# V's four spread loads moved behind the next step's context load, and eight places in DRAM for V rows

## The chip, the cores and the metric

The kernel runs on one core of a Trainium2 chip. The metric is device time in microseconds (us) of one execution, as the median of several runs.

## What is computed

Six residual layers over x of 64 sequences x 32 tokens x 256 features, all in float32, each on a layer norm of x:

```python
x = x + xattn0(ln(x), ctx, ctx, ...)   # softmax attention, 16 heads, first 32 rows of ctx (causal)
x = x + attn0(ln(x), ...)              # sign-flipped x as q, k, v; sigmoid scores, causal
x = x + ffn0(ln(x), ...)               # shared GEGLU + 12 experts, top 2
x = x + xattn1(ln(x), ctx, ...)        # below
x = x + attn1(ln(x), ...)              # rotary softmax attention, causal
x = x + ffn1(ln(x), ...)               # 8 experts, top 2, then a projection

# xattn1: each token picks one row of its 257 context rows, and attention runs over those rows
qp  = q @ Wq.T
idx = argmax(qp @ kv.T, axis=-1)
mem = take_along_axis(kv, idx)         # a gather of one 256-float row per token
mk, mv = split(mem @ Wkv.T, 2)
out = softmax(qh @ mk.T * scale) @ mv  # shared k and v for the 16 heads
return out @ Wc.T
```

## The kernel before, in words

The 2048 tokens are 16 tiles of 128 rows, four sequences each. The four attention layers are numbered k = 0 to 3 (xattn0, attn0, xattn1, attn1); k = 0, 1 run first, then the first expert block, then k = 2, 3, then the second expert block. Below, k = 2 is called the third layer and k = 1 the second.

Every engine has its own program, written out by hand, and semaphores between them. An attention layer is a software pipeline over steps `st`: in one step, tile `ta = st` gets its projections, `tb = st-1` its scores, `tv = st-2` its product with V, `to = st-3` its output projection, and `tf` (`st+1`, in the third layer `st+2`) its normalisation; the third layer has one more stage, `tc = st+1`, in which the row for each token is looked up. So V of tile t is made in step t and used in step t+2. Double-buffered tiles are chosen by the parity `u` of the step.

V is made as one row per token (VS), but its product needs it spread over a block-diagonal layout (VB). So V goes through DRAM: SyncE (SP) issues one DMA that stores VS to `v_rows` (L364, 136 KB), waits until that has landed (semaphore `vd`) and until the product that last read this half of VB is done (`o_ps`), and issues four loads of 34 KB from `v_rows` into VB (L368). `weigh_v` on PE (L1188) waits for them (`vb`).

At the head of its step SP prefetches the context: in the first layer CT, 128 KB (L356), in the third layer CXT, 1028 KB (L359), the 257 context rows of four sequences, transposed. Both are for tile `tf` and wait until the matmuls that last read the buffer are done. The first three CXT loads are issued ahead of the first V store, the other 13 one per step. The second and fourth layers have no such load.

In the third layer the looked-up rows come by a gather (MEM, 128 rows of 1 KB) that GpSimd (POOL) issues at L485: PE's context scores (L1207) go to VectorE (DVE), which finds the maximum and its place (L833, L835) and makes a row number (L838); POOL issues the gather; PE transposes MEM (L1058), does `weigh_v`, projects K (L1065); ScalarE (ACT) copies it out (L550), DVE spreads it (KB, L808), and behind that in DVE's order stands the next tile's look-up. In the same stage POOL issues two more gathers per tile, GY (L494, 128 rows of 1 KB each), which bring the first expert block's results for the combination into X (L721).

SP's order is what its program says: its DMAs start in that order on one queue, and a wait in front of one DMA holds all the later ones.

Of the kernel before, what the change touches and what calls it, by code (L numbers as in the profile page):

```python
# [14 lines left out]
F32 = mybir.dt.float32  # L15
# [10 lines left out]
P = 128  # L26
NT = B * T // P
BT = P // T
# [3 lines left out]
DV = H * VE  # L32
# [7 lines left out]
M1_TILES = (PAIRS + E1 * (P - 1)) // P  # L40
ROW_TILES = (PAIRS // P + E0, PAIRS // P + E1)
TAU = 1.5


def constants():
# [48 lines left out]
def build(nc, a, out):  # L94
    ctx = ExitStack()
    with ctx:
        def sb(name, shape, dt=F32):
            return ctx.enter_context(nc.sbuf_tensor(name, shape, dt))
# [4 lines left out]
        def new_sem(name):  # L103
            return ctx.enter_context(nc.semaphore(name))
# [3 lines left out]
        expert_rows = [nc.dram_tensor(f"expert_rows{m}", (n * P, D), F32).ap() for m, n in enumerate((M0_TILES, M1_TILES))]  # L108


        v_rows = nc.dram_tensor("v_rows", (2, P, DV), F32).ap()


        cst = sb("cst", [P, CONST.shape[1]])
# [10 lines left out]
        VS = sb("VS", [P, 2, 4, 4, VE])  # L125
        VB = sb("VB", [P, 2, BT, 4, 4 * VE])
# [94 lines left out]
        s = {n: [new_sem(f"s_{n}{i}") for i in range(2)] if n in PER else new_sem("s_" + n) for n in USES}  # L221

        def need(eng, sem, v):

            if not isinstance(v, int) or v > 0:
                eng.wait_ge(sem, v)

        def n_before(name, k):

            return NT * len([q for q in USES[name] if q < k])  # L230

        def wait(eng, name, k, count):

            need(eng, s[name], n_before(name, k) + count)

        def dma_count(name, k, at, d):

            return (n_before(name, k) // 2 + at.half(d) + 1) * PER[name]

        def wait_dma(eng, name, k, at, d):  # L240
            need(eng, s[name][at.par(d)], dma_count(name, k, at, d))
# [19 lines left out]
        def tiles_of(k, st):  # L261


            return (st + 2, st + 1, st, st - 1, st - 2, st - 3) if k == 2 else (st + 1, None, st, st - 1, st - 2, st - 3)
# [44 lines left out]
        def live(t, mid, n=NT):  # L309
            return t is not None and (mid or 0 <= t < n)  # L310
# [6 lines left out]
        def one(t):  # L317
            return bass.ds(t, 1)
# [12 lines left out]
        def _(sp):  # L331
# [11 lines left out]
            def ahead(v):  # L343


                return v if isinstance(v, int) else sp.to_reg(v)

            def attention_step(k, at):
                st, u, mid = at.st, at.u, at.mid
                tf, tc, ta, tb, tv, to = tiles_of(k, st)  # L350
                if live(ta, mid):
                    n_source, n_used = ahead(n_before("v_sb", k) + ta + 1), ahead(n_before("o_ps", k) + ta - 1)
                    n_stored, n_spread = ahead(dma_count("vd", k, at, 0)), ahead(dma_count("vb", k, at, -2))
                if k == 0 and live(tf, mid):
                    wait(sp, "v_ps", 0, tf - 1)
                    sp.dma_start(CT[:, 1 - u, :, :], a["ctx32"][:, one(tf), :, :]).then_inc(s["ctx"][at.par(1)], 16)  # L356
                if k == 2 and live(tf, mid):
                    wait(sp, "cs_ps", 2, tf - 1)
                    sp.dma_start(CXT[:, u, :, :, :], a["ctxT"][:, one(tf), :, :, :]).then_inc(s["cxt"][u], 16)  # L359
                if live(ta, mid):  # L360

                    need(sp, s["v_sb"], n_source)
                    need(sp, s["vb"][u], n_spread)
                    sp.dma_start(v_rows[u], VS[:, u, :, :, :]).then_inc(s["vd"][u], 16)  # L364
                    need(sp, s["vd"][u], n_stored)
                    need(sp, s["o_ps"], n_used)
                    for h in range(4):
                        sp.dma_start(VB[32 * h:32 * h + 32, u, :, h, :],  # L368
                                     v_rows[u].rearrange("(b k) (h e) -> h k b e", b=BT, h=4)[h]).then_inc(s["vb"][u], 16)

            def expert(m, t):

# [57 lines left out]
            for m in range(2):  # L430
                attention_pair(2 * m, attention_step)
                experts(m)
# [257 lines left out]
        def _(dve):  # L690
# [191 lines left out]
            def then(ins):  # L882

                done[0] += 1
                ins.then_inc(s_route_step, 1)
                dve.wait_ge(s_route_step, done[0])
# [10 lines left out]
            def route(m):  # L897
# [8 lines left out]
                if m == 0:  # L906
                    then(nc.vector.tensor_scalar(V, L, 1.0 / TAU, None, ALU.mult))
                else:
# [474 lines left out]
```

## Time and profile before

| | us |
|---|---|
| median of 3 runs | 1432.58 |
| lowest, highest | 1428.17, 1434.33 |
| the profiled execution, its own time | 1429.56 |
| its span in the trace | 1427.7 |

| stage | about, us from the start of the span | granted TensorE clock |
|---|---|---|
| first layer (k = 0) | 20 to 128 | 0.98 |
| second layer (k = 1) | 128 to 215 | 0.82 |
| third layer (k = 2), all steps with a CXT load | 733 to 862 | 0.99 |
| fourth layer (k = 3) | 870 to 1050 | 0.96 |

The rest of the span is the two expert blocks. A row of the trace gives start and length in us; a DMA's row is its issue, and what is called landing is the time from the issue to the semaphore that tells that all its data is there.

### The profile page before, as it was taken

The page shows a single profiled execution, that of the slowest core. Times are in us where ns is not written, and L with a number is a line of the kernel's source. Part 1 is how long each engine was busy: PE and PEld are TensorE (multiplying, and loading weights), DVE is VectorE, ACT ScalarE, POOL GpSimd, SP SyncE. Part 2 cuts the span into 40 slices and gives each one's busy share as a digit, 9 for nine tenths or more (in the row PEclk, how much of TensorE's full clock was granted, in tenths as well). Part 3 has the DMA queues.
Part 4 walks back from the last instruction along what each step waited for, and adds up shares of the span by engine and source line. Part 5 has one row for each costly group of instructions (what it writes and reads, how often), then busy time and mean ns, then how long its engine had stood idle before and what let it go on. Part 6 is the DMA issues. An engine that isn't in the chain of part 4 may idle for free.

```text
span 1427.7 us, 30489 instructions
## 1 busy us (share of the span) xinstructions
PE 1180.5 (83%) x10680; PEld 981.9 (69%) x10696; DVE 638.7 (45%) x1611; ACT 401.3 (28%) x1081; POOL 238.4 (17%) x269
## 2 busy tenths in 40 slices
PE   3998566899999999999679987788764079999976
PEld 3776445456999999999646655666653079999954
DVE  3777644522222222222258876666756022222233
ACT  2444324211222222222123332121122034344421
POOL 2112320440000000000043321111111700000034
PEclk9999865899999999999879999999985589999976
DMA  5444640521452146313545651111100253525323
GB/s 185 125 119 112 157 102 4 170 74 63 127 179 70 51 147 213 108 55 92 181 145 177 195 177 32 25 28 25 28 13 27 108 172 120 152 71 158 116 82 119
DMA packets 117477, 153.63 MB, mean 108 GB/s; under 512 B 47504, under 2 KB 102416, under 8 KB 112528
## 3 DMA queue, kind: packets, MB, share of 16 engines
q1 hardware_dynamic: 96336, 117.82, 27.4%
q10 hardware_dynamic: 14144, 15.77, 4.3%
q0 software_dynamic: 6912, 18.88, 4.0%
q8 instruction: 57, 0.93, 0.3%
q14 instruction: 28, 0.23, 0.0%
HBM read 111.26 MB, written 41.16 MB: 107 GB/s over the span
## 4 chain that ended last, share of the span: by engine, by line
PE 62%; DVE 13%; DMA 9%; issue 6%; POOL 5%; ACT 3%; SPq 1%; ACTq 0%; DVEq 0%
PE bank L1278 24%; PE bank L1287 12%; PE bank L1065 8%; DVE KB L808 6%; PE bank L1058 5%; DMA MEM<-in_ctx_rows,row 3%; PE bank L1072 3%; POOL sorted_rows L510 2%; DMA W<-in_W 2%; PE bank L1240 2%; PE bank L1257 2%; DMA GY<-expert_rows,pos 2%; PE bank L1246 2%; PE bank L1188 2%; POOL QK L479 1%
## 5 line engine op out<-in xcount | busy, mean ns | idle before, releaser
L1278 PE MATMUL bank<-XT,W 128*128 128x128 f32 x3312 | 385.3, 276 | 3.8 <-DMA W<-in_W 3.7
L1278 PEld LDWEIGHTS bank<-XT,W 128*128 128x128 f32 x3312 | 377.9, 193 | 5.3 <-issue 3.4
L994 DVE SCALAR_TENSOR_TENSOR HB<-bank,W,GS 128x128 f32<-128x128 f32 x414 | 126.1, 346 | 316.0 <-PE bank L1278 316.0
L1287 PE MATMUL bank<-W,HB 128*128 128x256 f32 x828 | 192.0, 379 | 0.0
L647 ACT ACTIVATE GS<-bank,W 128x128 f32<-128x128 f32 x414 | 129.7, 364 | 198.1 <-PE bank L1278 198.1
L494 POOL DMA_INDIRECT GY<-expert_rows,pos x64 | 61.7, 964 | 646.1 <-DMA expert_rows<-YS 624.7
L550 ACT COPY XT<-bank 128x256 f32<-128x256 f32 x178 | 66.4, 373 | 346.5 <-PE bank L1058 346.3
L1287 PEld LDWEIGHTS bank<-W,HB 128*128 128x128 f32 x828 | 151.2, 190 | 17.2
L808 DVE TENSOR_TENSOR KB<-QK,cst 128x1024 f32<-128x1024 f32 (+1 forms) x96 | 96.1, 1043 | 31.9 <-POOL QK L479 11.9
L1058 PE MATMUL bank<-cst,XN 128*128 128x128 f32 x224 | 59.2, 357 | 54.6 <-DVE XN L873 14.4
L1002 DVE TENSOR_TENSOR YS<-bank,b 128x256 f32<-128x256 f32 x82 | 34.8, 424 | 141.4 <-PE bank L1287 141.4
L453 POOL TENSOR_TENSOR rstd<-var,minus_half 128x1 f32<-128x1 f32 x64 | 41.3, 646 | 278.5 <-DVE var L709 278.5
L510 POOL DMA_INDIRECT sorted_rows<-XNA,pos x64 | 66.2, 1035 | 85.8 <-DVE pos L961 66.9
L1058 PEld LDWEIGHTS bank<-cst,XN 128*128 128x128 f32 x224 | 32.1, 178 | 67.6 <-issue 32.3
L1058 PE MATMUL bank<-cst,XS 128*128 128x128 f32 x164 | 31.9, 277 | 55.0 <-DMA XS<-sorted_rows 53.9
L1090 PE MATMUL bank<-KB,QK 128*32 128x256 f32 x512 | 40.5, 391 | 38.1 <-DVE KB L808 37.2
L1188 PE MATMUL bank<-VB,PT 128*32 128x68 f32 x2048 | 45.8, 231 | 30.7 <-issue 23.0
L1188 PEld LDWEIGHTS bank<-VB,PT 128*32 128x32 f32 x2048 | 34.9, 112 | 48.9 <-issue 39.0
L1058 PEld LDWEIGHTS bank<-cst,XS 128*128 128x128 f32 x164 | 23.0, 143 | 63.6 <-DMA XS<-sorted_rows 55.1
L550 ACT COPY OT<-bank 128x256 f32<-128x256 f32 x48 | 17.9, 373 | 124.9 <-PE bank L1058 124.9
L713 DVE TENSOR_SCALAR XN<-X,mv,rstd 128x256 f32<-128x256 f32 x64 | 38.8, 606 | 24.9 <-POOL rstd L453 24.9
L1134 PE MATMUL bank<-cst,PR 128*128 128x128 f32 x256 | 44.6, 303 | 0.0
(161 smaller groups left out, 1517.1 us busy)
## 6 DMA issues: line engine op xcount, KB each, us to landing
W<-in_W SPq DMA_DIRECT2D x12, 1542.0 KB, 6.9
CXT<-in_ctxT SPq DMA_DIRECT2D x16, 1028.0 KB, 5.1
XS<-sorted_rows SPq DMA_DIRECT2D x82, 128.0 KB, 2.0
b<-in_b SPq DMA_DIRECT2D x82, 128.0 KB, 3.1
expert_rows<-YS SPq DMA_DIRECT2D x82, 128.0 KB, 2.6
W<-in_W SPq DMA_DIRECT2D x9, 1028.0 KB, 5.5
W<-in_W SPq DMA_DIRECT2D x12, 768.0 KB, 5.9
v_rows<-VS SPq DMA_DIRECT2D x64, 136.0 KB, 1.9
```

What stands on the lines that cost most here:

```text
L494: nc.gpsimd.indirect_dma_start(out=GY[:, t % 2, c, :], out_offset=None, in_=expert_rows[m], in_offset=bass.IndirectOffsetOnAxis(ap=pos[:, ...
L510: nc.gpsimd.indirect_dma_start(out=sorted_rows[m], out_offset=bass.IndirectOffsetOnAxis(ap=pos[:, c, t:t + 1], axis=0), in_=XNA[:, t, :], ...
L550: return nc.scalar.copy(out_, in_)
L647: last = nc.scalar.activation(GS[:, par, i, :], bank[1 + par][:, i * P:(i + 1) * P], ACT.Gelu if m == 0 else ACT.Identity, bias=bias)
L808: nc.vector.tensor_tensor(KB[:, u, c, 0:n, :], src.unsqueeze(1).to_broadcast([P, n, P]), m_.unsqueeze(2).to_broadcast([P, n, P]), ALU.mult ...
L994: last = nc.vector.scalar_tensor_tensor(out=HB[:, u, 2 * r + i, :], in0=bank[3 + par][:, i * P:(i + 1) * P], scalar=bias, in1=GS[:, par, i ...
L1058: last = nc.tensor.transpose(dst[:, c * P:(c + 1) * P], src[:, c * P:(c + 1) * P], ident)
L1065: last = mm(dst[:, j * P:(j + 1) * P], w[:, c, j * P:(j + 1) * P], src[:, c, :], start=(c == 0), stop=(c == C2 - 1))
L1134: last = nc.tensor.transpose(bank[5][:, g * P:(g + 1) * P], PR[:, u, from_[g] * P:(from_[g] + 1) * P], ident)
L1188: last = mm(bank[6][32 * b:32 * b + 32, g * 4 * VE:(g + 1) * 4 * VE], PT[:, u, g, 32 * b:32 * b + 32], VB[:, u, b, :, g * VE:(g + 1) * VE] ...
L1278: last = mm(bank[bk][:, i * P:(i + 1) * P], W1[:, u, col:col + P], XT[:, u, c, :], start=(c == 0), stop=(c == 1))
L1287: last = mm(dst, HB[:, 1 - u, j, :], W2[:, 1 - u, j * D:(j + 1) * D], start=(j == 0), stop=(j == 2 * R - 1))
```

## The change

SP's program alone is changed, in the attention layers, and the DRAM tensor that V goes through. The four spread loads of a tile are no longer issued behind the tile's own store but in the next step, behind that step's CT or CXT load and ahead of that step's store (`tb` is the tile of the step before). They keep their two waits, on the landing of the store and on `o_ps`, with the same counts. `v_rows` has eight places instead of two, chosen by the tile's number, so the store waits for the spread loads of eight tiles ago (`-VR`) and no more for those of two tiles ago. The wait counts are no longer put into registers ahead of the step.

```diff
+VR = 8
-        v_rows = nc.dram_tensor("v_rows", (2, P, DV), F32).ap()
+        v_rows = nc.dram_tensor("v_rows", (VR, P, DV), F32).ap()
...
             def attention_step(k, at):
                 st, u, mid = at.st, at.u, at.mid
                 tf, tc, ta, tb, tv, to = tiles_of(k, st)
-                if live(ta, mid):
-                    n_source, n_used = ahead(n_before("v_sb", k) + ta + 1), ahead(n_before("o_ps", k) + ta - 1)
-                    n_stored, n_spread = ahead(dma_count("vd", k, at, 0)), ahead(dma_count("vb", k, at, -2))
                 if k == 0 and live(tf, mid):
                     wait(sp, "v_ps", 0, tf - 1)
                     sp.dma_start(CT[:, 1 - u, :, :], a["ctx32"][:, one(tf), :, :]).then_inc(s["ctx"][at.par(1)], 16)
                 if k == 2 and live(tf, mid):
                     wait(sp, "cs_ps", 2, tf - 1)
                     sp.dma_start(CXT[:, u, :, :, :], a["ctxT"][:, one(tf), :, :, :]).then_inc(s["cxt"][u], 16)
+                if live(tb, mid):
+                    wait_dma(sp, "vd", k, at, -1)
+                    wait(sp, "o_ps", k, tb - 1)
+                    for h in range(4):
+                        sp.dma_start(VB[32 * h:32 * h + 32, 1 - u, :, h, :],
+                                     v_rows[tb % VR].rearrange("(b k) (h e) -> h k b e", b=BT, h=4)[h]).then_inc(s["vb"][1 - u], 16)
                 if live(ta, mid):
-
-                    need(sp, s["v_sb"], n_source)
-                    need(sp, s["vb"][u], n_spread)
-                    sp.dma_start(v_rows[u], VS[:, u, :, :, :]).then_inc(s["vd"][u], 16)
-                    need(sp, s["vd"][u], n_stored)
-                    need(sp, s["o_ps"], n_used)
-                    for h in range(4):
-                        sp.dma_start(VB[32 * h:32 * h + 32, u, :, h, :],
-                                     v_rows[u].rearrange("(b k) (h e) -> h k b e", b=BT, h=4)[h]).then_inc(s["vb"][u], 16)
+                    wait(sp, "v_sb", k, ta + 1)
+                    wait_dma(sp, "vb", k, at, -VR)
+                    sp.dma_start(v_rows[ta % VR], VS[:, u, :, :, :]).then_inc(s["vd"][u], 16)
```

SP's order in the third layer, from the store of one tile to the store of the next but one, before (names: `v_rows<-VS` the store, `VB<-v_rows` the spread loads, `s_...` the semaphore waited on):

```order
L364 DMA v_rows<-VS 128x272 [waits s_vb0,s_v_sb]
L368 DMA VB<-v_rows 32x4x68 [waits s_o_ps,s_vd0]
L368 DMA VB<-v_rows 32x4x68 x3
L359 DMA CXT<-in_ctxT 128x2056 [waits s_cs_ps]
L364 DMA v_rows<-VS 128x272 [waits s_vb1,s_v_sb]
L368 DMA VB<-v_rows 32x4x68 [waits s_o_ps,s_vd1]
L368 DMA VB<-v_rows 32x4x68 x3
L359 DMA CXT<-in_ctxT 128x2056 [waits s_cs_ps]
L364 DMA v_rows<-VS 128x272 [waits s_vb0,s_v_sb]
```

The same place in the changed kernel:

```order
L367 DMA v_rows<-VS 128x272 [waits s_vb0,s_v_sb]
L357 DMA CXT<-in_ctxT 128x2056 [waits s_cs_ps]
L362 DMA VB<-v_rows 32x4x68 [waits s_o_ps,s_vd0]
L362 DMA VB<-v_rows 32x4x68 x3
L367 DMA v_rows<-VS 128x272 [waits s_vb1,s_v_sb]
L357 DMA CXT<-in_ctxT 128x2056 [waits s_cs_ps]
L362 DMA VB<-v_rows 32x4x68 [waits s_o_ps,s_vd1]
L362 DMA VB<-v_rows 32x4x68 x3
L367 DMA v_rows<-VS 128x272 [waits s_vb0,s_v_sb]
```

The CXT load has changed places with the four spread loads and the wait on `vd` in front of them; it stands directly behind the store.

SP's order in the second layer, before:

```order
L364 DMA v_rows<-VS 128x272 [waits s_vb1,s_v_sb]
L368 DMA VB<-v_rows 32x4x68 [waits s_o_ps,s_vd1]
L368 DMA VB<-v_rows 32x4x68 x3
L364 DMA v_rows<-VS 128x272 [waits s_vb0,s_v_sb]
L368 DMA VB<-v_rows 32x4x68 [waits s_o_ps,s_vd0]
```

and in the changed kernel:

```order
L367 DMA v_rows<-VS 128x272 [waits s_vb1,s_v_sb]
L362 DMA VB<-v_rows 32x4x68 [waits s_o_ps,s_vd1]
L362 DMA VB<-v_rows 32x4x68 x3
L367 DMA v_rows<-VS 128x272 [waits s_vb0,s_v_sb]
L362 DMA VB<-v_rows 32x4x68 [waits s_o_ps,s_vd0]
```

With no load at the head of a step nothing has moved there: the head of the next step is the same point of SP's program as the end of this one. The fourth layer is the same; in the first layer the CT load has moved as the CXT load has in the third.

## Rows read from the trace of the kernel before

**Rows 1.** Chain that ended last, shares by line, 700 to 870 us

```profile
by line: DMA MEM<-in_ctx_rows,row 26.7%; DVE KB L808 22.2%; PE bank L1065 11.4%; issue 5.3%; PE bank L1188 5.0%; DMA GY<-expert_rows,pos 4.7%; PE bank L1058 4.3%; DVE idx L835 4.2%; ACT QK L550 3.6%; DVE top L833 3.1%; POOL GY L494 2.4%; DV
```

**Rows 2.** The same chain over one third-layer step: start, length, what

```profile
770.01 2.92 DMA MEM<-in_ctx_rows,row
...
772.97 0.44 PE bank L1058 x2
...
774.02 1.10 PE bank L1065 x8
...
775.55 2.36 DVE KB L808 x2
...
777.92 0.35 DVE top L833
...
779.26 2.60 DMA MEM<-in_ctx_rows,row
...
782.35 0.61 PE bank L1188 x32
```

**Rows 3.** SP's timeline in the third layer: start, length of the issue

```profile
768.37 0.34 SPq L364 DMA_DIRECT2D v_rows<-VS  x1
770.50 1.74 SPq L368 DMA_DIRECT2D VB<-v_rows  x4
772.29 0.46 SPq L359 DMA_DIRECT2D CXT<-in_ctxT  x1
777.62 0.34 SPq L364 DMA_DIRECT2D v_rows<-VS  x1
780.86 1.77 SPq L368 DMA_DIRECT2D VB<-v_rows  x4
782.67 0.43 SPq L359 DMA_DIRECT2D CXT<-in_ctxT  x1
...
799.25 0.42 SPq L359 DMA_DIRECT2D CXT<-in_ctxT  x1
```

**Rows 4.** Stores of the third layer's first two steps, SP's timeline

```profile
731.92 0.33 SPq L364 DMA_DIRECT2D v_rows<-VS  x1
...
741.87 0.34 SPq L364 DMA_DIRECT2D v_rows<-VS  x1
```

**Rows 5.** The gathers behind those two stores, chain of waits

```profile
732.89 2.82 DMA MEM<-in_ctx_rows,row
...
742.64 2.71 DMA MEM<-in_ctx_rows,row
```

**Rows 6.** All MEM gathers, tile's view: the 16 issues (length in ns), landing

```profile
L485 POOL DMA_INDIRECT MEM<-in_ctx_rows,row x16: 944/952/982, 722.7 to 861.8; - x16
...
DMA to landing us min/median/max: 2.6/2.8/3.0
```

**Rows 7.** The 24 GY gathers between 735 and 845 us, landing

```profile
DMA to landing us min/median/max: 3.2/4.2/5.5
```

**Rows 8.** GY gather behind the CXT load of 782.67: its issue, its landing

```profile
L494 POOL DMA_INDIRECT GY<-expert_rows,pos x1: 984/984/984, 783.1 to 783.1; - x1
...
DMA to landing us min/median/max: 4.8/4.8/4.8
```

**Rows 9.** GY gather behind the CXT load of 799.25: its issue, its landing

```profile
L494 POOL DMA_INDIRECT GY<-expert_rows,pos x1: 982/982/982, 800.9 to 800.9; - x1
...
DMA to landing us min/median/max: 3.8/3.8/3.8
```

**Rows 10.** The 13 CXT loads of 730 to 850 us, landing

```profile
DMA to landing us min/median/max: 4.9/5.1/6.0
```

**Rows 11.** DMA issues of the page: count, KB each, median us to landing

```profile
v_rows<-VS SPq DMA_DIRECT2D x64, 136.0 KB, 1.9
...
CT<-in_ctx SPq DMA_DIRECT2D x16, 128.0 KB, 3.5
```

**Rows 12.** V stores of the second layer (128 to 220 us), landing

```profile
DMA to landing us min/median/max: 1.8/2.7/4.9
```

**Rows 13.** SP's timeline in the first layer, one step

```profile
46.65 0.34 SPq L364 DMA_DIRECT2D v_rows<-VS  x1
...
53.41 0.34 SPq L364 DMA_DIRECT2D v_rows<-VS  x1
```

## The prediction

> **What bounds the kernel now.** The change touches SP alone, so I first asked which stages could feel SP. The chain of waits over the third layer answers that there a transfer binds: the MEM gather has 26.7% of 700 to 870 us, more than any other line [rows 1]. Read in order of time, one step is a closed loop with no slack: the gather lands after 2.92 us, PE transposes it at once at 772.97, weighs V, projects K at 774.02, DVE spreads K at 775.55 for 2.36 us, looks up the next tile at 777.92, and the next gather goes out at 779.26 [rows 2]. The step is 779.26 - 770.01 = 9.25 us. A gather that lands x later makes the step x longer.
>
> SP's row in the same stretch shows what stands where. The V store is issued at 777.62, the spread loads at 780.86 (3.2 us were spent on the store's landing), the CXT load at 782.67 [rows 3]. The MEM gather of 779.26 falls between the store and the CXT load. All 16 MEM gathers land in 2.6 to 3.0 us [rows 6]: none has a CXT load beside it.
>
> **The change part by part.**
>
> *Third layer, the CXT load moves ahead.* It now follows the store with only its own wait, on context scores that PE does ahead of the V projection, so that wait is always over. It goes out 0.38 us behind the store (0.34 of issue and a gap): at 778.0 instead of 782.67. The gather that sets the loop is issued at 779.26, so 1.26 us behind 1028 KB instead of 3.4 us ahead of them. The trace of before holds a near copy of this: the first of the two GY gathers of each step, of the same 128 KB, goes out 0.5 to 1.7 us behind a CXT load. One issued 0.47 us behind (783.14 against 782.67) lands after 4.8 us [rows 3, 8]; one issued 1.65 us behind (800.90 against 799.25) after 3.8 us [rows 3, 9]. In both cases that is 5.3 to 5.45 us after the CXT issue, and the CXT load itself lands 4.9 to 6.0 us after it, median 5.1 [rows 10]. So a gather that starts inside the CXT load lands with it. I take 5.2 us after the CXT issue.
>
> Per step: landing after 5.2 - 1.26 = 3.94 us instead of a median of 2.8 [rows 6], +1.1 us. The first two steps are worse, since there the gather follows the store sooner: 732.89 - 731.92 = 0.97 and 742.64 - 741.87 = 0.77 us [rows 4, 5], less 0.38 is 0.59 and 0.39 behind CXT, so 4.6 and 4.8 us instead of 2.82 and 2.71: +1.8 and +2.1. 13 CXT loads are moved [rows 10], each with one gather behind it: 11 x 1.1 + 1.8 + 2.1 = **+16 us**. For the bounds, the slowest GY gather in this stretch took 5.5 us [rows 7], 2.7 more than a free one, 13 x 2.7 = +35; and the lowest price, zero, if the gather were not held at all.
>
> *Third layer, the spread loads move behind CXT.* They still wait for the store's landing, now beside the CXT load: at the worst value seen here, 3.2 us, they are issued by 3.2 + 1.8 = 5.0 us behind the store and land, at a price like that of a CT load of 128 KB, 3.5 us [rows 11], by 8.5 us. They are wanted in step t+2: the tile stored at 768.37 is weighed at 782.35, 14.0 us later [rows 2, 3]. So two steps of other work hide them, with 5.5 us left: nothing. Were that cover gone, PE would wait for VB at L1188 in every step. The GY gathers, used a step later, no longer run beside CXT; they were not waited for, so that gives nothing either. CXT is there 4.7 us sooner and wanted in step t+2: nothing.
>
> *First layer, the CT load moves ahead.* SP issues it while it would have waited for the store's landing anyway (median 1.9 us against an issue of some 0.45 [rows 11]). The 128 KB sit ahead of the spread loads in the queue, at most 3.5 us; a step there is 53.41 - 46.65 = 6.76 us [rows 13], so V is wanted 13.5 us after its store, against 2 + 1.8 + 3.5 + 3.5 = 10.8. No gather runs in this layer. Zero.
>
> *Second and fourth layers.* The order is the same instruction by instruction. What is left is the store's wait on the spread loads of two tiles before, now of eight: those loads are two rounds old on the same queue. The store follows the loads ahead of it at once. Zero. *Eight places:* the same bytes in rows of the same length; no row shows a price for another place. Between -14 us (the rival below) and a like amount the other way I take zero.
>
> **Sum.** The profiled execution took 1429.56 us (span 1427.7); +16 makes 1445.6. The median of before is 3.0 above that execution, so the forecast for the median is 1432.6 + 16 = **1448.6 us**. With the limits of the first GY gathers (3.8 and 4.8 us, +1.0 to +1.9 per gather) its own range is 1445 to 1457.
>
> **The rivals.**
>
> *The gather takes turns with CXT and is held for its own bytes alone.* The price of bytes from two rows: CXT 1028 KB in 5.1 us, a store of 136 KB in 1.9 [rows 10, 11], (5.1 - 1.9)/892 = 0.0036 us per KB, 0.46 us for 128 KB. Twice that time instead of once: 13 x 0.46 = +6, 1438.6 us. For it: one GY gather of the stretch took only 3.2 us [rows 7]. Against it: both single rows above land with the CXT load, and the median is 4.2. The Trainium skill ("DMA: Bandwidth & Descriptors", "Queues, rings and completion order") has each DMA engine go round its queues packet by packet, by which the 128 KB of a gather would be through long before 1028 KB; the rows of GY speak against reading it so.
>
> *Nothing is felt:* the gather's data is through before the CXT data begins, or the queue holds CXT back. 1432.6 us. The issue of a DMA says nothing of when its data moves, which speaks for it; [rows 8, 9] speak against.
>
> *It costs more.* The second GY gathers lie at the 4.2 us median and above, up to 5.5, and PE now waits over 1.5 us longer in some steps, after which the granted clock can fall; at the half clock the K projection alone adds up to 1.1 us to the loop. 13 x 2 = +26: 1459 us, and up to 1468 by the bound above.
>
> *Faster.* In the second layer SP's own round trip sets the pace: store, landing, four loads, store. The store lands there after 1.8/2.7/4.9 us [rows 12]. If what holds it is that store and loads alternate between the same two places in DRAM, eight places bring it to 1.8: 16 x 0.9 = 14 us, 1418 us. That outweighs the third layer only if the gather is also left alone, since 16 is more than 14. Against it: all 64 stores have a median of 1.9 with the same two places [rows 11], so the places don't cost much elsewhere.
>
> **How the numbers follow.** The gather lands with CXT: 0.64. Takes turns: 0.12. Costs more: 0.12. Nothing felt: 0.07. Faster: 0.05. A measurement of this kernel tells some 0.5%, 7 us, from no change: 1425.4 to 1439.7. Faster takes the last case, 0.05; same takes "nothing felt" and two thirds of "takes turns", 0.15; slower the rest, 0.80. The range 1437 to 1462 leaves out "nothing felt", "faster", a little of "takes turns" and the upper part of "costs more", 0.2 in all.
>
> **What would show it.** CXT issues right behind the V stores, MEM landing near 3.9 to 4.2 us in the median and up to 4.8 in the first steps, the third layer's steps at 10.3 us instead of 9.25, GY landing nearer 3 us, PE's wait at L1058 for MEM up by some 15 us, and the other stages of the same length within 2 or 3 us. The forecast is wrong if MEM keeps its 2.8 us, if the loop finds another slack, or if the second layer changes its length.

## The result, and the profile after

| | before | changed |
|---|---|---|
| median, us | 1432.09 (4 runs) | 1468.35 (4 runs) |
| lowest, highest | 1428.17, 1434.33 | 1465.6, 1468.81 |
| ratio to before, 95% interval | | 1.0252 (1.0226 to 1.0278) |
| span of the profiled execution | 1427.7 | 1467.0 |

The change costs 36 us. The forecast was +16 us, 1448.6, with a range up to 1462.

Where it went can be read from SP's timeline alone, since the V stores divide both programs in the same way. The third layer's first V store is at 731.92 us before [rows 4]; the rows are the fourth layer's first, and then both of the changed kernel:

```profile
879.00 0.34 SPq L364 DMA_DIRECT2D v_rows<-VS  x1
```

```profile
726.46 0.33 SPq L367 DMA_DIRECT2D v_rows<-VS  x1
...
918.47 0.34 SPq L367 DMA_DIRECT2D v_rows<-VS  x1
```

Taken between such stores (the first layer from its own first store to the second layer's first, 23.16 to 135.19 us before), the stages are:

| stretch, us | before | changed | difference |
|---|---|---|---|
| first layer | 112.0 | 107.1 | -4.9 |
| second layer, store to store | 76.7 | 76.0 | -0.7 |
| second to third layer | 520.1 | 520.5 | +0.4 |
| third layer | 147.1 | 192.0 | +44.9 |
| fourth layer, store to store | 166.7 | 166.8 | +0.1 |
| the rest | 382.0 | 381.8 | -0.2 |

So the place of the loss is the forecast one, nearly three times as large, and there is a gain in the first layer where I had put zero. The stretches are those of one profiled execution each.

**The gather.** The tile's view of MEM in the changed kernel, all 16 and then the 13 with a CXT load beside them (726 to 878 us); it answers to [rows 6]:

```profile
DMA to landing us min/median/max: 2.7/5.2/6.0
...
DMA to landing us min/median/max: 4.8/5.4/6.0
```

and PE's waits for MEM (us in total, times, longest), before between 731 and 851 us and changed between 726 and 878 us:

```profile
PE bank L1058 <- DMA MEM<-in_ctx_rows,row: 8.3, 13, 1.3
```

```profile
PE bank L1056 <- DMA MEM<-in_ctx_rows,row: 34.4, 12, 3.8
```

That is 26 us more, where the prediction had some 15.

The GY gathers, now without CXT beside them, land after 2.8 us in the median (31 of them, 700 to 915 us) instead of the 4.2 of [rows 7]. A gain from it shows nowhere, as forecast:

```profile
DMA to landing us min/median/max: 2.7/2.8/5.1
```

**One step.** SP's timeline in the third layer of the changed kernel, to be laid beside [rows 3]:

```profile
809.51 0.34 SPq L367 DMA_DIRECT2D v_rows<-VS  x1
809.89 0.43 SPq L357 DMA_DIRECT2D CXT<-in_ctxT  x1
811.27 1.75 SPq L362 DMA_DIRECT2D VB<-v_rows  x4
823.14 0.34 SPq L367 DMA_DIRECT2D v_rows<-VS  x1
```

CXT goes out 0.38 us behind the store, as said. But the spread loads go out another 1.4 us later, and the chain of waits shows the gather between the two:

```profile
799.20 5.63 DMA MEM<-in_ctx_rows,row
...
805.92 1.10 PE bank L1063 x8
...
811.15 5.78 DMA MEM<-in_ctx_rows,row
...
816.98 0.44 PE bank L1056 x2
817.42 1.06 PE bank L1186 x32
818.48 2.02 PE bank L1063 x8
...
820.93 2.36 DVE KB L806 x2
...
824.64 5.99 DMA MEM<-in_ctx_rows,row
```

This step takes 824.64 - 811.15 = 13.49 us against 9.25 in [rows 2]. Two things are in it: the gather (5.78 us against a median of 2.8) and PE's part of the loop, in which the V product took 1.06 us and the K projection 2.02, against 0.61 and 1.10 one step earlier. PE had waited 3.56 us for MEM ahead of it (in brackets; the step before, 2.97):

```profile
804.87 0.44 PE L1056 MATMUL bank<-cst,MEM 128*128 128x128 f32 x2 [2.97 <-DMA MEM<-in_ctx_rows,row]
...
816.98 0.44 PE L1056 MATMUL bank<-cst,MEM 128*128 128x128 f32 x2 [3.56 <-DMA MEM<-in_ctx_rows,row]
```

Over the 12 steps from 726 to 877 us the K projection kept its length in three, behind waits of 2.7 to 3.0 us, and was longer (1.7 to 2.1 us) in nine, behind waits of 2.2 to 3.8 us. So the length of the one wait ahead does not tell by itself which step is slow; before, the longest of these waits was 1.3 us.

The granted clock in four of the steps (length, busy time of PE, PEld, DVE, ACT, POOL, then clock, DMA share, GB/s):

```profile
799.20:811.15 11.95, 8.76 (x105) 6.03 (x104) 7.84 (x18) 3.49 (x9) 3.46 (x4) 1.00 0.53 162
811.15:824.64 13.49, 9.86 (x101) 6.81 (x100) 7.64 (x18) 3.36 (x9) 3.45 (x5) 0.87 0.39 126
...
850.01:863.60 13.59, 10.81 (x99) 7.32 (x99) 7.72 (x17) 3.25 (x8) 3.45 (x5) 0.75 0.40 129
863.60:877.02 13.42, 10.83 (x100) 7.36 (x98) 7.72 (x17) 3.25 (x8) 3.44 (x4) 0.75 0.40 130
```

A step with a clock below 1.00 has a part at the lower level, 1.2 GHz; before, every third-layer step with a CXT load, the first apart, was at 1.00.

**The 45 us added up.** In the chain of waits the 13 gathers take 69.2 us instead of 36.7: 32 of the 45 us. The other 12 are the rest of the loop, in the main V product and K projection at the lower clock.

### The profile page after: what moved, and what is told of

Its sections match the earlier page's. It is cut to its first block, busy times and chain, and to the rows that moved or that the text cites. A ratio compares the mean times of both kernels' runs of the same rounds, so it can differ in the third digit from the quotient of the medians.

```text
span 1467.0 us, 30499 instructions
## 1 busy us (share of the span) xinstructions
PE 1206.4 (82%) x10696; PEld 995.8 (68%) x10696; DVE 639.2 (44%) x1611; ACT 400.0 (27%) x1081; POOL 238.0 (16%) x269
## 4 chain that ended last, share of the span: by engine, by line
PE 58%; DVE 12%; DMA 11%; issue 8%; POOL 7%; ACT 2%; SPq 2%; ACTq 0%; DVEq 0%; POOLq 0%
PE bank L1276 23%; PE bank L1285 11%; PE bank L1063 9%; DMA MEM<-in_ctx_rows,row 5%; DVE KB L806 5%; PE bank L1056 4%; POOL sorted_rows L508 2%; PE bank L1070 2%; DMA GY<-expert_rows,pos 2%; DMA W<-in_W 2%; PE bank L1238 2%; PE bank L1255 2%; PE bank L1244 2%; POOL QK L477 1%; DVE RT L784 1%
## 5 line engine op out<-in xcount | busy, mean ns | idle before, releaser
L1285 PE MATMUL bank<-W,HB 128*128 128x256 f32 x828 | 192.0, 379 | 0.0
L1186 PE MATMUL bank<-VB,PT 128*32 128x68 f32 x2048 | 49.7, 244 | 27.8 <-issue 15.8
L1186 PEld LDWEIGHTS bank<-VB,PT 128*32 128x32 f32 x2048 | 38.0, 120 | 46.5 <-issue 33.8
L1063 PE MATMUL bank<-XT,Wq 128*128 128x128 f32 x256 | 41.1, 311 | 3.8 <-ACT XT L548 3.1
```

Of the source, the lines that this page charges most:

```text
L1063: last = mm(dst[:, j * P:(j + 1) * P], w[:, c, j * P:(j + 1) * P], src[:, c, :], start=(c == 0), stop=(c == C2 - 1))
L1186: last = mm(bank[6][32 * b:32 * b + 32, g * 4 * VE:(g + 1) * 4 * VE], PT[:, u, g, 32 * b:32 * b + 32], VB[:, u, b, :, g * VE:(g + 1) * VE] ...
L1285: last = mm(dst, HB[:, 1 - u, j, :], W2[:, 1 - u, j * D:(j + 1) * D], start=(j == 0), stop=(j == 2 * R - 1))
```

## The experiments

There are eleven further runs, of ten kernels (e10 is e7 again). All diffs are against the changed kernel. "Third layer" is the stretch of the table above; medians and ratios are to the kernel before, run on the same chip.

| kernel | third layer, us | MEM lands, median us | time, us | ratio (95% interval) |
|---|---|---|---|---|
| before | 147.1 | 2.8 | 1432 to 1434 | 1 |
| changed | 192.0 | 5.2 | 1468.35 | 1.0252 (1.0226 to 1.0278) |
| e1_cxt_back | 148.2 | 2.9 | 1425.87 | 0.9952 (0.9937 to 0.9968) |
| e2_only_cxt | 187.3 | 5.1 | 1472.38 | 1.0278 (1.0241 to 1.0315) |
| e3_two_places | 190.8 | 5.0 | 1468.25 | 1.0238 (1.0196 to 1.0279) |
| e4_spread_after_gather | 182.3 | 4.7 | 1460.16 | 1.0191 (1.0167 to 1.0214) |
| e5_half_ahead | 166.9 | 3.8 | 1441.27 | 1.0063 (1.0043 to 1.0084) |
| e6_pe_filled | 180.1 | 4.7 | 1458.77 | 1.018 (1.0157 to 1.0204) |
| e7_cxt_waits_for_mem | 146.2 | 2.7 | 1422.36 | 0.9934 (0.9904 to 0.9963) |
| e8_filled_spread_after | 166.7 | 4.0 | 1448.49 | 1.0118 (1.0082 to 1.0153) |
| e9_only_first_ct | 146.6 | | 1431.25 | 1.0013 (0.9993 to 1.0033) |
| e10_cxt_waits_again (e7 again) | 146.8 | | 1424.59 | 0.9953 (0.9938 to 0.9969) |
| e11_first_two_ct | 147.1 | | 1429.77 | 0.998 (0.9965 to 0.9995) |

**Which part of the change costs, which gives.** In `e1_cxt_back` the CXT load goes back behind the spread loads:

```diff
-                if k == 2 and live(tf, mid):
-                    wait(sp, "cs_ps", 2, tf - 1)
-                    sp.dma_start(CXT[:, u, :, :, :], a["ctxT"][:, one(tf), :, :, :]).then_inc(s["cxt"][u], 16)
                 if live(tb, mid):
...
+                if k == 2 and live(tf, mid):
+                    wait(sp, "cs_ps", 2, tf - 1)
+                    sp.dma_start(CXT[:, u, :, :, :], a["ctxT"][:, one(tf), :, :, :]).then_inc(s["cxt"][u], 16)
                 if live(ta, mid):
```

> The changed kernel, but in the third layer the CXT load stands behind the spread loads again, as before the change; CT stays ahead of them in the first layer, and there are eight places. Theory A (all of the loss is the CXT load that overtakes the MEM gather; the CT load issued 4.5 us sooner in the first layer's start takes away PE's 3.5 us wait for it): MEM lands after 2.8 us again, the third layer is as before, and the median is some 5 us below before, 1427. Rival B (the eight places or the new step order cost something of their own): at or above before, 1432 to 1440.

In `e2_only_cxt` the CT load of the first layer is put back instead, in the same way (`if k == 0 and live(tf, mid)`, three lines moved behind the spread loads).

> The changed kernel, but in the first layer the CT load stands behind the spread loads, as before the change; only the CXT load is ahead. Theory A: the first layer loses its 5 us again, PE waits 3.5 us for the third CT tile, and the median is that of the changed kernel plus 5, 1473. Rival B (the first layer's start was shortened by something else): 1468, as the changed kernel.

Theory A held in both. One load moved back takes the third layer from 192.0 to 148.2 us and the whole to 0.9952 of before; the other takes away the first layer's gain (112.4 us against 107.1) and leaves 187.3 in the third. In `e3_two_places` the places are two again:

```diff
-VR = 8
+VR = 2
```

> The changed kernel with two places in DRAM for V rows instead of eight; the store waits for the spread loads of two tiles ago again. Theory A (the places cost and give nothing): as the changed kernel, 1468, all layers of the same length. Rival B (the places matter to the stores or to the second layer): a difference of 5 us or more.

1468.25 against 1468.35: the places cost and give nothing that shows, and neither does the store's wait on the spread loads of two tiles before. The changed kernel, e2 and e3 have the same order in the third layer, and their stretches are 192.0, 187.3 and 190.8 us long: one profiled stretch of this order is good to some 5 us.

**Order or overlap?** `e7_cxt_waits_for_mem` leaves SP's order as changed, but CXT waits at its place until the gather has landed:

```diff
                 if k == 2 and live(tf, mid):
                     wait(sp, "cs_ps", 2, tf - 1)
+                    if live(ta, mid):
+                        wait_dma(sp, "mem", 2, at, 0)
                     sp.dma_start(CXT[:, u, :, :, :], a["ctxT"][:, one(tf), :, :, :]).then_inc(s["cxt"][u], 16)
```

> The changed kernel with the same order of DMAs, but in the third layer the CXT load waits at its place until the step's MEM gather has landed; the spread loads stand behind it and so are later too. Theory A (the loss is that the two transfers run at the same time, not the order): MEM after 2.8 us, the third layer as before, 1427. Rival B (the spread loads behind CXT come too late for the V product): MEM after 2.8 us, but PE waits at the V product, 1435 to 1470.

MEM lands after 2.7 us and the third layer is 146.2 us long, so what costs is that the two transfers run at the same time:

```profile
DMA to landing us min/median/max: 2.7/2.7/3.0
```

It also bears out the slack that the prediction gave the spread loads: they stand behind a CXT load that goes out some 4.5 us behind the store, and the layer is no longer than before:

```profile
764.00 0.34 SPq L369 DMA_DIRECT2D v_rows<-VS  x1
768.50 0.35 SPq L359 DMA_DIRECT2D CXT<-in_ctxT  x1
```

`e5_half_ahead` gives half the dose:

```diff
-PER = {"ctx": 16, "cxt": 16, "vd": 16, "vb": 64, "mem": 16}
+PER = {"ctx": 16, "cxt": 32, "vd": 16, "vb": 64, "mem": 16}
...
-                    sp.dma_start(CXT[:, u, :, :, :], a["ctxT"][:, one(tf), :, :, :]).then_inc(s["cxt"][u], 16)
+                    sp.dma_start(CXT[:, u, 0:1, :, :], a["ctxT"][:, one(tf), 0:1, :, :]).then_inc(s["cxt"][u], 16)
                 if live(tb, mid):
...
+                if k == 2 and live(tf, mid):
+                    sp.dma_start(CXT[:, u, 1:2, :, :], a["ctxT"][:, one(tf), 1:2, :, :]).then_inc(s["cxt"][u], 16)
                 if live(ta, mid):
```

> The changed kernel, but each CXT load of the third layer is two loads of 514 KB: the first half ahead of the spread loads as in the changed kernel, the second half behind them. Theory A (a gather lands with what is ahead of it on the DMA engines): the first half lands some 3.3 us after its issue, MEM after 3 to 3.6 us, PE's waits stay short and the clock stays up, and the median is 1432 to 1440. Rival B (one large load in flight is what counts, whatever its size): MEM stays above 4.5 us, 1460.

MEM lands after 3.8 us in the median, 1.0 of the 2.4 us that a whole CXT load adds, and the third layer loses 19.8 us instead of 44.9. The direction is that of theory A, the numbers a little above its bounds (3.6 us, 1440): the CXT halves land after 4.1 us in the median, later than the 3.3 I had expected. That the clock stays up did not come in: it was 0.93 over 12 steps (728.71 to 857.44 us).

```profile
DMA to landing us min/median/max: 2.9/3.8/4.9
```

**Why 45 us and not 16.** Two suspects: the clock, and the spread loads that run beside gather and CXT. `e4_spread_after_gather` takes away the second:

```diff
                     wait(sp, "o_ps", k, tb - 1)
+                    if k == 2 and live(ta, mid):
+                        wait_dma(sp, "mem", 2, at, 0)
                     for h in range(4):
```

> The changed kernel, but in the third layer the four spread loads also wait until the MEM gather of the step has landed, so that only the CXT load runs beside the gather. Theory C (the CXT load alone holds the gather until it has landed itself, and the spread loads queued beside add up to 2 us more): MEM lands 5.2 us after the CXT issue, after 4 to 4.8 us instead of a median of 5.2, the third layer's 13 steps get about 1 us shorter each, 1450 to 1455. Rival D (the spread loads do nothing to the gather): MEM keeps its median of 5.2 us or more, 1468.

`e6_pe_filled` takes away the first; the matmuls write to columns 384 to 512 of PSUM bank 6, which nothing reads:

```diff
+                        for _ in range(12):
+                            mm(bank[6][:, 384:512], ident, ident, start=True, stop=True, skip_group_check=True)
                         wait_dma(pe, "mem", 2, at, 0)
```

> The changed kernel with 12 matmuls of 128 x 128 more in each third-layer step, written to a part of a PSUM bank that nothing reads, directly ahead of PE's wait for the MEM gather (1.4 us at the full clock, inside a wait of 2.8 us on average). Theory E (part of the loss is the clock: PE's longer waits let the granted clock fall to half in some steps, which adds 0.45 us to the V product and 0.9 us to the K projection in the loop): granted clock of the stage 0.97 or more instead of 0.87, MEM's landing unchanged, and some 8 to 12 us less, 1458. Rival F (the clock is not felt or not to be held by this): 1468 or, if the matmuls delay the transpose of MEM, more.

Each of these calls is two matmuls in the trace, so the filling took 2.8 us of a step and not 1.4; in most steps it ended at the gather's landing or just behind it, and the chain of waits then runs through the filling. So a part of what the clock gives back may be spent again on the filling itself. Its effect on the clock is in the row of 12 third-layer steps, which is 0.98, as it was before over the same steps (731.92 to 841.54 us), against 0.86 in the changed kernel's row:

```profile
731.28:869.31 138.03, 130.77 (x1420) 98.18 (x1416) 90.50 (x201) 38.87 (x93) 41.43 (x48) 0.98 0.49 152
```

```profile
726.46:876.58 150.12, 113.27 (x1136) 75.90 (x1132) 90.98 (x201) 38.46 (x93) 41.43 (x48) 0.86 0.44 139
```

More work on PE made the kernel 10 us faster than the changed one: theory E. The expectation had MEM's landing unchanged, and there it missed: the median fell from 5.2 to 4.7. At the full clock PE is through with the V projection sooner, so the V store and CXT go out earlier against the gather, 1.3 us ahead of it in all but one step. In the changed kernel this distance is anything from -0.4 to +1.3 us, 0.6 in the mean.

`e4` gave 8 us: 1460.16, some 5 us above the 1450 to 1455 of theory C; the clock was still low (0.87 over the same steps). It isolates the rule, though. Its CXT loads (728 to 860 us) land after

```profile
DMA to landing us min/median/max: 4.9/5.1/5.9
```

and each MEM gather landed 0.2 to 0.4 us behind the CXT load of its step, whether it was issued just ahead of that load (741.38 against 741.43) or 1.3 us behind it. In `e8_filled_spread_after` both are taken away, with 7 calls (14 matmuls) of filling:

> The changed kernel with both: the spread loads wait for the MEM gather, and PE has 7 calls of filling matmuls (14 of 128 x 128, 1.7 us at the full clock) ahead of its wait for MEM. Theory G (what the prediction left out is the fallen clock, which also brings the gather closer behind the CXT issue, and the spread loads beside it; without both a step costs what was forecast): clock 0.97 or more, gather 1.25 us behind the CXT issue and landing after 4.1 to 4.2 us in every step, a step of 10.5 us, and a median 16 us above the version with CXT behind the spread loads (1426), 1442 to 1450. Rival H (something else remains): 1455 or more.

```profile
771.87 4.09 DMA MEM<-in_ctx_rows,row
...
776.00 0.44 PE bank L1058 x2
...
777.05 1.10 PE bank L1065 x8
...
778.58 2.36 DVE KB L808 x2
...
782.28 4.00 DMA MEM<-in_ctx_rows,row
```

That is the step of the prediction: a gather of 4.0 us, a step of 782.28 - 771.87 = 10.41 us (forecast 3.94 and 10.3), the whole stretch at clock 1.00. Not every step was so: of 13 gathers, nine took 3.9 to 4.3 us, two 4.5 and 4.6, and two 5.2 and 5.3, which landed some 1.4 and 1.7 us behind their CXT load. The third layer is 166.7 us, 19.6 more than before, and the 13 gathers account for 19.2 of them. The median is 1448.49, at the upper end of theory G; the profiled execution, 1443.53, is the fastest of the four. So of the 45 us, some 20 belong to the gather landing with CXT (21 by the medians: 16.5 above before, and the first layer's 5), and the others to the clock, the spread loads and what the two do together. In the stretches e6 alone takes off 12 and e4 alone 10, in the medians 10 and 8; what each does without the other is not told apart better than that.

**The first layer.** The gain was not in the prediction. In the kernel before, PE waited 3.5 us for one CT load, which stood behind the first store's landing and the first spread loads (waits, 22 to 70 us):

```profile
PE bank L1065 <- DMA CT<-in_ctx: 3.5, 1, 3.5
```

`e9_only_first_ct` has CXT behind the spread loads and only that one CT load ahead (`and st <= 1` on the CT load at the head of the step, and the same three lines with `and st > 1` behind the spread loads).

> The version with CXT behind the spread loads, and in the first layer only the third CT load (the first that has a V store ahead of it) stands ahead of the spread loads; the 13 later CT loads stand behind them, as before the change. Theory A (the gain is the pipeline's start alone: that one load was held behind the first store's landing and the first spread loads): as the version with all CT loads ahead, 0.995 of before. Rival B (each of the CT loads gives a little): at or near before, 0.998 to 1.

Rival B came in, it gave nothing: 1.0013. The stall had moved one tile on; the fourth CT load stood behind spread loads that waited for the second store to land:

```profile
PE bank L1066 <- DMA CT<-in_ctx: 3.1, 1, 3.1
```

`e11_first_two_ct` (`st <= 2`, `st > 2`) puts the next one ahead too.

> As the version in which only the third CT load stands ahead of the spread loads, but now the third and the fourth CT load do, and the 12 later ones stand behind them. In that version PE waited 3.1 us at the projections for the fourth tile instead of 3.5 us for the third: the fourth load stood behind spread loads that waited 4.7 us for a store to land. Theory A (the gain is the start alone, but it takes two loads, since the second store also lands late): PE's wait for CT in the first layer is gone and the median is 0.995 to 0.996 of before. Rival B (the stall moves on to the fifth load, or each load gives a little): 0.998 to 1.001.

0.998 (0.9965 to 0.9995) is rival B's value: the stall has moved on to the two loads behind, smaller and split:

```profile
PE bank L1066 <- DMA CT<-in_ctx: 2.7, 2, 1.7
```

With all CT loads ahead (e1) PE has no wait for CT in the layer after 22 us, and the ratio is 0.9952. The wait alone is 3.5 us, the gain 4.9. The rest is the clock after the stall: the first layer of the kernel before, of e11 and of the changed kernel (length, busy time of PE, and so on, as above):

```profile
23.16:135.19 112.03, 100.25 (x1524) 79.08 (x1508) 82.99 (x187) 46.62 (x124) 20.45 (x32) 0.98 0.48 119
```

```profile
23.19:132.83 109.64, 98.65 (x1523) 77.51 (x1508) 83.00 (x187) 46.60 (x124) 20.43 (x32) 1.00 0.49 122
```

```profile
22.86:129.97 107.11, 98.65 (x1524) 77.51 (x1508) 82.96 (x187) 46.49 (x124) 20.40 (x32) 1.00 0.52 125
```

PE's busy time and its wait for CT together are 103.8 us before, 103.4 in e9 (clock 0.98, layer 111.8 us), 101.4 in e11 and 98.7 in the changed kernel: 0.4, 2.4 and 5.1 us less, and the layer is 0.3, 2.4 and 4.9 us shorter. So it is a stall in the filling of the pipeline that a single load only hands on. How many loads it takes exactly was not tried.

**The faster version.** Both e1 and e7 are clear of before. e7's first value, 0.9934, was run again:

> The same kernel as the one in which CXT waits for the MEM gather, in more rounds, to tell it from the version with CXT behind the spread loads (0.9952 of before). Theory A (both keep CXT and MEM apart, the rest is noise): 0.995, intervals that overlap. Rival B (keeping CXT off the gather altogether is worth more than the order of before): 0.993, clear of 0.9952.

0.9953 (0.9938 to 0.9969): no better than e1, 0.9952. Either is the version to keep, about 7 us under the kernel before.

## Why the prediction was wrong

- **That the MEM gather closes the third layer's loop:** right. Gathers later by 2.5 us in the mean (5.33 instead of 2.82) made the steps longer by at least that.
- **CXT at 0.38 us behind the store:** right (809.89 - 809.51).
- **That a gather started inside a CXT load lands with it:** right, and e4 shows it as 0.2 to 0.4 us behind CXT's landing. With this rule and an untouched rhythm e8 gives the forecast step in nine of 13 steps. **The 5.2 us after CXT's issue** were a little low: both rows that they were taken from say 5.3 and 5.45, and e4's median is 5.4.
- **The failing step is the term "+1.1 us per step" of the sum.** It measured 2.5 us in the gather, and 3.45 in the whole step: 44.9/13, beyond the bound of +35 for the layer too. The gather's part was mis-sized for two reasons, and the rest of the step, the lower clock, was put at nothing. First, the term took the 1.26 us between CXT's issue and the gather's as fixed. That distance is made by PE and DVE; at the lower clock PE's V projection, and with it the store and CXT, comes later against the gather (CXT at 798.81, MEM at 799.20; 0.6 us in the mean), and the gather then waits for nearly the whole of CXT. Secondly, the spread loads, whose cost I had looked for only at their own consumer, run beside the gather too: at the same distance of 1.3 us behind CXT, MEM takes 4.7 to 5.2 us with them (e6, where the first step's took 6.2) and mostly 3.9 to 4.3 without (e8), and in two steps of the changed kernel, 1.3 and 1.1 us behind CXT, 5.8 and 6.0.
- **The clock** stood in the prediction as a rival of 0.12, "it costs more", up to 1468: that rival came in. That the total, 1468.35, stands at its upper bound is luck: the third layer lost 10 us more than that bound allows, the first layer's unforeseen 5 us took half of it back, and the profiled execution of before, from which the stretches are taken, lies 2.5 us under the median of before. The clock should have been in the sum. The trace shows what came ahead of the slow work, in the step above: PE waited 3.56 us for MEM, and then the K projection took 2.02 us instead of 1.10. The Trainium skill ("TensorE: Matmul & The Clock Gate", "HAM oscillation — how this bites in real kernels") describes a kernel in which each tile's wait for a DMA makes the next tile start at the low clock; this trace agrees in nine of the 12 steps, and in three the K projection kept its length. The second layer of the profile before, where PE waited 14 times ahead of the V product, up to 4.3 us, had a clock of 0.82, and was a row to price it by.
- **First layer, "zero":** wrong by -5 us. The argument asked what the moved load does to the spread loads, and not who waits for the moved load itself. PE's 3.5 us wait for CT was in the profile of before, and the lower clock behind it made up the rest.
- **Second and fourth layers, eight places, the spread loads' own slack, GY, CXT sooner: nothing.** Right (-0.7, +0.1 us, e3, e7).
- **"Takes turns", 0.12:** no; e4's gathers landed behind CXT every time, also those issued with it or just ahead.

## What to carry to other kernels

When a large transfer is moved, look for the small ones whose waiting engine closes a loop, and price them by a row in which the same kind of transfer runs beside the large one; then let the loop turn once more: a longer wait lowers the clock, and a lower clock changes the distances on which the price rested. And ask of a moved load not only what it now stands in front of but who waits for it, above all in the first steps of a pipeline. If a load can wait for the small transfer at no cost, a semaphore wait in front of it keeps the two apart in the new order as well; here it was worth as much as the old order (1424.59 against 1425.87), not more.

## What was not expected of the hardware

- A gather of 128 KB beside a load of 1028 KB lands with the load, not after its share: issued from just ahead of it to 1.3 us behind it, always 0.2 to 0.4 us after the load's landing (e4, 13 steps). In e8 two of 13 landed later than that, by over 1 us, and this was not followed up. The Trainium skill ("DMA: Bandwidth & Descriptors", "Queues, rings and completion order") has a rule that fits this better than the taking of turns that I had weighed: the increment of a semaphore lands only after every earlier write of its DMA engine, across its queues. No run here separates the data's arrival from the semaphore's, so the cause stays open.
- 24 matmuls a step that compute nothing, placed in a wait, made the kernel 10 us faster than the changed one (e6, 1458.77 against 1468.35), with the granted clock back from 0.86 to 0.98.
